# Writing out the batches of a fused attention and FFN layer, freeing GpSimd's first roots of one wait, and new instruction orders

### What does this kernel compute?

```python
# x: (4, 1024, 256) float32; 16 query heads, 4 key/value heads, head size 16
def attn(x, Wq, bq, Wk, bk, Wv, bv, Wo, bo):
    q, k, v = x @ Wq + bq, x @ Wk + bk, x @ Wv + bv        # split in heads
    xq, xk = _apply_rope(q, cos, sin), _apply_rope(k, cos, sin)   # rounded to bfloat16
    qk = einsum('bhtd,bhsd->bhts', xq, repeat(xk, 4))
    qk = where(causal, qk, -inf)
    a = softmax(qk, axis=-1) * 256 ** (-0.5)
    return einsum('bhts,bhsd->bhtd', a, repeat(v, 4)) @ Wo + bo

def ffn(x, w1, w2, w3):                                    # 256 -> 704 -> 256
    hidden = sigmoid(x @ quantize(w1).T) * (x @ quantize(w2).T)
    return hidden @ quantize(w3).T                         # quantize: -1, 0, 1 by the mean of |w|

x = x + layernorm(attn(layernorm(x)))
x = x + layernorm(ffn(layernorm(x)))
```

### What does the change do?

It does three things. `all_batches` becomes a Python loop, so the four batches are written out one behind the other on each engine and all semaphore values are constants. GpSimd's wait for the rotation tables ahead of its first roots goes (VectorE still waits for them before it uses them). The letter strings of all engines are replaced, and the first batch gets one of its own. The bank table of the maxima is written in another way: with EARLY = 0 it gives the same banks and the same counts as before.

```diff
+EARLY = 0
+def max_banks():
+    table, last = [], {}
+    for n in range(NG * NA):
+        bank = n % 2 if n < NA + EARLY else n % A_BANKS
+        left = last.get(bank, -1) + 1
+        table.append((bank, max(left, NA) if n >= NA else left))
+        last[bank] = n
+    return table
+MAX_BANKS = max_banks()
+FIRST_WIDE = next(n for n in range(NA, NG * NA) if MAX_BANKS[n][0] == A_BANKS - 1)
 def max_bank(g, u, banks=2):
-    if g == 0:
+    if g == 0 and banks > 2:
         return u % banks, u - banks + 1
-    n = (g - 1) * NA + u
-    return n % A_BANKS, NA + max(0, n - A_BANKS + 1)
+    return MAX_BANKS[g * NA + u]
...
 TENSOR_START = ordered((
-    "EEPEPEPEPEPEPEPPoKmmmmmmmWmmmmmmmmmmmmmmmmmmmmmWWmmmmmmmWmWWq"), START_STEPS)
+    "EEPEPEPEPEPEPEPPoKmmmmmmmmmmmmmWWmmmmmmmmmmmmmmmmmmmmmmmWWWWq"), START_STEPS)
+TENSOR_FIRST = ordered((
+    "msmsssmmsmsssmsmsmvssmmQmmsvsmmsssmsssmvvmmmvssmmmstsmsmmsssmvsmmssmmsvsssmmmssvmmssmmssvssmmssqmssv"
...
 TENSOR_WHOLE = ordered((
-    "ssmssmmssmmssmsmvmmsmsssQmsmvsmssmmsssmmvvsmmmvsmsmstmmsssmvsmsmmsssmmvmsmsmssvmsmssmmsssvssmmssqssv"
+    "ssssmsmssmmsmsssmssmvmmQmmvmssmmsssmssmmvvmmssvmmmsstmmsssmmvsmsmmsssmmvmmsssmmvssmmsssvsmssmssqvssm"
...
 VECTOR_START = ordered((
-    "PPRRPPRRPPRRoPPRRzzzmmmmmmmmmmmmmmmmmmmmmmmmmmmmmmmmmmmmi"), START_STEPS)
+    "PPRRPPRRPPRRPoPRRzzzmmmmmmmmmmmmmmmmmmmmmmmmmmmmmmmmmmmmi"), START_STEPS)
...
         def all_batches(eng, body):
-            with eng.Fori(0, NB - 1) as b:
+            for b in range(NB - 1):
                 body(b, b + 1)
             body(NB - 1, None)
...
-                if g == 1 and u == A_BANKS - 1:
+                if U == FIRST_WIDE:
                     pe.wait_ge(z2_ready, FROM + b * NT)
...
-                              "turn_next_max": turn_queries_max}}, TENSOR_LAST if nxt is None else TENSOR_WHOLE, b, nxt)
+                              "turn_next_max": turn_queries_max}}, TENSOR_LAST if nxt is None else TENSOR_FIRST if b == 0 else TENSOR_WHOLE, b, nxt)
...
-            pool.wait_ge(rope_in, 16)
             for h in range(2):
                 mean_x(0, h)
             run_start({"project": rotate}, GPSIMD_START)
```

More of the change, by code:

```diff
@@ L81 @@
     "score": [(g, qd, h) for g in range(NG) for qd in range(NQ) for h in range(GH)],
-    "values": by_group(NQ), "max": [(g, u) for g in range(1, NG) for u in range(NA)], "split": numbered(NG)[1:],
+    "values": by_group(NQ), "max": [(g, u) for g in range(1, NG) for u in range(EARLY if g == 1 else 0, NA)], "split": numbered(NG)[1:],
     "turn_queries": [(2,), (3,)], "turn_queries_max": numbered(NG)[1:], "keep_values": [()],
     "turn_out": by_group(NC), "normal": by_group(NC), "turn_back": by_group(NC, KT),
-    "turn_keys": [()], "max_next": by_group(NA, 1), "split_next": [(0,)], "turn_next_max": [(0,)],
+    "turn_keys": [()], "max_next": by_group(NA, 1) + [(1, u) for u in range(EARLY)], "split_next": [(0,)], "turn_next_max": [(0,)],
     "stats_x": BLOCKS, "mean_x": numbered(NC), "norm_x": BLOCKS, "turn_x": BLOCKS, "project": BLOCKS, "rotated": BLOCKS,
-    "times_wo": BLOCKS, "y_spread": BLOCKS, "y_square": BLOCKS, "y_mean": BLOCKS, "residual": BLOCKS, "add_x": BLOCKS,
+    "keep_v": BLOCKS, "keep_y": BLOCKS, "times_wo": BLOCKS, "y_spread": BLOCKS, "y_square": BLOCKS, "y_mean": BLOCKS, "residual": BLOCKS, "add_x": BLOCKS,
     "x1_spread": BLOCKS, "x1_mean": BLOCKS, "scaled": BLOCKS, "split_x": BLOCKS, "turn_x1": BLOCKS, "lower": BLOCKS,
@@ L90 @@
     "finish": BLOCKS}
+FIRST_STEPS = STEPS | {"max": [(g, u) for g in range(1, NG) for u in range(NA)]}
 START_STEPS = STEPS | {"max": by_group(NA, 1), "split": [(0,)], "turn_queries_max": [(0,)], "total": [()],
-                       "quantise": numbered(3), "turn_weights": numbered(3 * KT), "centre": numbered(KT + 1)}
+                       "quantise": numbered(3), "turn_weights": numbered(3 * KT), "centre": numbered(KT), "bias_out": [()]}
 SCALAR_STEPS = {"values": [(g, qd) for g in range(NG) for qd in ENDS]}
@@ L108 @@
 TENSOR_START = ordered((
-    "EEPEPEPEPEPEPEPPoKmmmmmmmWmmmmmmmmmmmmmmmmmmmmmWWmmmmmmmWmWWq"), START_STEPS)
-TENSOR_WHOLE = ordered((
-    "ssmssmmssmmssmsmvmmsmsssQmsmvsmssmmsssmmvvsmmmvsmsmstmmsssmvsmsmmsssmmvmsmsmssvmsmssmmsssvssmmssqssv"
[L112 to L115, removed]
@@ L116 @@
-TENSOR_LAST = ordered((
[L117 to L121, removed]
-SCALAR_START = ordered((
-    "EEEPEEEEPEPPPPKWWWWWWq"), START_STEPS, SCALAR_STEPS)
+    "EEPEPEPEPEPEPEPPoKmmmmmmmmmmmmmWWmmmmmmmmmmmmmmmmmmmmmmmWWWWq"), START_STEPS)
@@ new lines @@
+TENSOR_FIRST = ordered((
+    "msmsssmmsmsssmsmsmvssmmQmmsvsmmsssmsssmvvmmmvssmmmstsmsmmsssmvsmmssmmsvsssmmmssvmmssmssvssmmmssqmssv"
+    "sssmmmvvsssmmmsssmvsmssmmstssmmsssmsvvvmsmssQsmsmmvsmssmmtsmvsssmmmvmmsssmmssmmssmsssmsmmsssvvqsssvv"
+    "mssmmssmmvssmmssstmmsssvssvsssmmsssmvvsssmmmbmsssvsbmmmstmsssmmvmmsmsmsssmsmmsvmsssmmmsssvsEvsEPsssv"
+    "EqvvPEPsEPsssEPssEPssEssPssPsssvssvvvssstKtsssbvwsMMsswMssswsMMwsMsssvvsssTsMMsssvvssssMMTsssTvvvMTM"
+    "tMGbMOMwMMwGwOMMwGOGOGOTGOTMMTTMMGOGOGMdMMdMOGOMGMOGMMOMdMMdMMddNdd"), FIRST_STEPS)
@@ new lines @@
+TENSOR_WHOLE = ordered((
+    "ssssmsmssmmsmsssmssmvmmQmmvmssmmsssmssmmvvmmssvmmmsstmmsssmmvsmsmmsssmmvmmsssmmvssmmsssvsmssmssqvssm"
+    "mssmsmssmvvmssmmmvsssmmtssmsvsssmmsmsssvvmmsssmmsQsmssmmvmmmssstmmmsssvvmsmmsssvsssmmssvsssmmmqsssvv"
+    "mssmssmvmsssmmmssmstmsssmvvsssmmssmssmvvsssbmmssvmsbmsmtmsmmssmvmssmsmssmmssmmvsssmmmsssvssEvssEPEss"
+    "qvvvssPEsPEPEssPEPssstsEsPssPsssvsssvssvvKtsssbvwssMMwMssswsssMMswMvsssvsssMMssvvTsssssvTssMvsTMMvTt"
+    "MMGbMOMwMMwGwOwGOGOMGTOGTMOMTTMMGOMMGOGMMdMMOMdGMMOGOGMOdMMdMMddNdd"), STEPS)
@@ new lines @@
+TENSOR_LAST = ordered((
+    "ssmsmsssQsssmmmvssmmmssvmssmssssmmmssmvvsmmsmvmmmssstmsmmsssmmvmsmssmmmsvmmsssmmvmsssmmmsvsmssvqsmmv"
+    "sssmssmsmmssvmsssmmmsvmssstsmssmmsssvsmssmmssvmvsssQmmsvmmssmtsmmsssmvmsssmmmsvvssmsmmsssvvssmssmsmq"
+    "vvmssstsmmssmmssvsssmmssvsmmssmmsssmsmsvvmmsssmvmsssmmmbsssmmvmsssmmmsmsmssmvmbmmsssmsvtsssvsssqvvss"
+    "ssssvsssvsssssstsssvvvstssbssswssswssswssswssvvvTssvsTsssTsssssvsssvTvvGtOGbOGwOwwGOwGOGTOTTTGOdGOdG"
+    "OGOGdOGOddddd"), STEPS)
+SCALAR_START = ordered((
+    "EEEEPPEEEEPPPPKWWWWWWq"), START_STEPS, SCALAR_STEPS)
@@ L125 @@
+SCALAR_FIRST = ordered((
+    "ssssssssssssssssssssvQsssssssssssssssssssssssssqssssssssvssssssssssssssssvssQsssssssssssssssssssssqs"
+    "ssssssvssssssssssssssssvsssbsssbssssssssssssssssEsssEssssqEEEsssEsEssssEvsssssssssvsssKbssssssssssss"
+    "ssssTssssssssTssssTvTgbgpgpgpTTggTTpppggppggpgppgpN"), FIRST_STEPS, SCALAR_STEPS)
 SCALAR_WHOLE = ordered((
-    "ssssssssssssssssssssvQssssssssssssssssssssssssssqssssssvsssssssssssssssvssssssQsssssssssssssssssssss"
-    "qssssssvsssssssssssssssvsbssssbsssssssssssssssssssEsssssEvEqEEssssEEssEssssssssssssssvKbssssssssssss"
@@ L128 @@
-    "ssssssTssssssssTssTvTgbpgpggTppggTTTpgpgppggppggppN"), STEPS, SCALAR_STEPS)
+    "sssssssssssssQsssssssvsssssssssssssssssssssssssqsssssssvsssssssssssssssvssssQssssssssssssssssssssssq"
+    "ssssssvssssssssssssssssvssssbsbssssssssssssssssssssEssEssqEEssEEsssvEssssEsssssssssssvKbssssssssssss"
+    "ssssssssTssssTssssTvTbgpggpgTTTpgTppggpgppgpgpggppN"), STEPS, SCALAR_STEPS)
 SCALAR_LAST = ordered((
-    "ssssssssQsssssssssssvsssssssssssssssssssssssssssqsssssssvssssssssssssssssvssssQsssssssssssssssssssss"
@@ L131 @@
-    "ssqvsssssssssssssssssssssvssssssssssssssbsssssbsssssssqssssssvssssssssssssvssssbsssssssssssssTssTsss"
-    "TsssssssssTvggbppggpgpTpgTTTpgpggpgppggpp"), STEPS, SCALAR_STEPS)
+    "ssssssQssssssssssssssssvsssssssssssssssssssssssqssssssssvssssssssssssssssssvsssQssssssssssssssssssss"
+    "ssqvssssssssssssssssssssvsssssssssssssssssbbssssssssssqssssssvssssssssssssvsssbssssssssssssssTsssTss"
+    "sssTssssssTvggbppgpgggTTTpTppgpggpgppggpp"), STEPS, SCALAR_STEPS)
 VECTOR_START = ordered((
-    "PPRRPPRRPPRRoPPRRzzzmmmmmmmmmmmmmmmmmmmmmmmmmmmmmmmmmmmmi"), START_STEPS)
+    "PPRRPPRRPPRRPoPRRzzzmmmmmmmmmmmmmmmmmmmmmmmmmmmmmmmmmmmmi"), START_STEPS)
@@ L136 @@
+VECTOR_FIRST = ordered((
+    "mmmmmmmmmmmmmmmmmmmmmmmtmmmmmnmmAAmmmmmmimmmmmmmAAmmmmmmmtnmmmmBmmmmmmAmmAAmmmmmmmtmmminmAmmBmmmmmmt"
+    "mmmCCmCmmnmmmCmmmmmmmmmmmmmmmmmmtCnCCiPRPRCPRPPRRPPRRPRtntnwyMMZwMryZwyMaZxrXMMrwcyaaZxMMXxrXalxccXl"
+    "MclMMltnMMMgMwyMZMwyraZwyxrXZwagxyrMaZggcrxXXalxcXcMlMclMlggMMgMMMgdMdDDggffMMgMMMgdDMMdfDMMfdDIdDff"
+    "dDdDff"), FIRST_STEPS)
 VECTOR_WHOLE = ordered((
-    "mmmmmmmmmmmmmmmmmmAmmmmmmtmmmmmmmmmAmmmnimmmmmmmmmmmmAmmmmAtmmmnBmmmAAmmmmmmmmAmmmtmmmniAmmmmmmmmmtB"
@@ L138 @@
-    "mmmmmnCmmmCmmCCmmmmmmmmmmmmmmmmmtiCnCCCPRPPRRPPRRPPRPRRtntnwyMZMwryaMZwMxyMZrXMarwacyxZxXMrMXaclxXcl"
-    "MclMMltnMMMgMwMyZMwryaZwxyrZgXawrxyacZggxrXXalxcMXclMclMlggMMggMMMdMdDgDMMgfMfMgMgMdDMMdfDMMfdDIdfDf"
+    "mmmmmmmmmmmmmmmmmmAmmmmmmmtmmmmAmmmmmmnmimmmmmmmmmmmmAAmtmmmnmmmmmmmmmmmmmmmtBAAmAmnmmmimmCmmmmmmmmm"
+    "ACtmmmBmnmCmCmmmmmmmmmmmmmmtmmmmminCCCPCRPPRPRRPPRRPPRRtntnwyMZMwrMyaZwMMxyrXZwMyrZaaxMcXMxrXaclxXcl"
```

(26 more changed lines are left out.)

### What does the profiler show before the change?

One profiled execution on the slowest core, in us unless ns is written; L12 is line 12 of the kernel. 1 busy time (PEld: TensorE's weight loads), 2 busy tenths in 40 slices (PEclk: granted clock), 3 DMA queues, 4 the chain that ended last, 5 costly groups with the idle time before them and its releaser, 6 DMA issues.

```text
span 797.6 us, 16772 instructions
## 1 busy us (share of the span) xinstructions
PE 724.3 (91%) x4678; PEld 338.9 (42%) x4678; DVE 647.3 (81%) x1389; ACT 480.5 (60%) x1030; POOL 250.5 (31%) x441
## 2 busy tenths in 40 slices
PE   2688999999997999999988999999989999999975
PEld 1423344454544344454445344455445433334433
DVE  4997999877986998986988899886998897855654
ACT  3615787777342778857442678867542678777431
POOL 3001023113465031121457222211456321213466
PEclk9878999999999999999999999999999999999989
DMA  6040000001002200001001300001000200000001
GB/s 217 21 138 1 1 2 2 1 1 41 16 7 65 93 1 1 2 2 40 15 1 41 122 2 2 1 2 37 18 2 27 80 1 1 1 2 1 1 15 39
DMA packets 19711, 21.22 MB, mean 27 GB/s; under 512 B 2720, under 2 KB 17312, under 8 KB 19616
## 3 DMA queue, kind: packets, MB, share of 16 engines
q1 hardware_dynamic: 19616, 20.06, 8.3%
HBM read 11.67 MB, written 4.19 MB: 20 GB/s over the span
## 4 chain that ended last, share of the span: by engine, by line
PE 78%; DVE 10%; issue 5%; ACT 2%; POOL 2%; DMA 1%; SPq 0%; DVEq 0%; POOLq 0%; ACTq 0%
PE psF L529 17%; PE psF L506 16%; PE psA L485 15%; PE psF L584 8%; PE psA L421 5%; PE psX L555 4%; DVE pmax L838 3%; PE psA L488 3%; PE psX L539 2%; PE psX L605 2%; PE psA L605 2%; PE psX L427 1%; POOL rt L1008 1%; PE psA L410 1%; PE psX L548 1%
## 5 line engine op out<-in xcount | busy, mean ns | idle before, releaser
L838 DVE TENSOR_REDUCE pmax<-psA 128x4 f32<-128x512 f32 x576 | 365.6, 683 | 43.7 <-PE psA L485 33.1
L692 ACT ACTIVATE probs<-psF 128x512 f32<-128x512 f32 (+3 forms) x768 | 328.5, 493 | 118.7 <-PE psF L506 115.6
L485 PE MATMUL psA<-kpad,qta 128*128 128x512 bf16 x576 | 200.0, 389 | 8.7 <-DVE pmax L838 4.6
L506 PE MATMUL psF<-qtb,kpad 128*128 128x512 bf16 (+3 forms) x768 | 196.9, 331 | 9.2 <-issue 6.3
L1039 POOL TENSOR_SCALAR_AFFINE_SELECT probs<-probs 128x512 f32<-128x512 f32 x128 | 82.1, 642 | 379.0 <-ACT probs L692 378.9
L506 PEld LDWEIGHTS psF<-qtb,kpad 128*128 128x128 bf16 x768 | 69.4, 98 | 134.7 <-ACT probs L692 75.4
L529 PE MATMUL psF<-probs,vones 128*32 128x512 f32 (+3 forms) x1152 | 117.0, 496 | 0.0
L485 PEld LDWEIGHTS psA<-kpad,qta 128*128 128x128 bf16 x576 | 55.2, 99 | 92.8 <-DVE pmax L838 54.3
L1056 POOL TENSOR_TENSOR probs<-gt,probs 128x512 f16<-128x512 f32 x48 | 55.2, 1160 | 42.4 <-ACT probs L729 42.4
L1008 POOL TENSOR_TENSOR rt<-ve,neghalf 128x1 f32<-128x1 f32 (+1 forms) x104 | 62.0, 596 | 8.6
L719 ACT ACTIVATE sg<-psF 128x512 f32<-128x512 f32 x48 | 28.1, 593 | 50.7 <-PE psF L584 50.7
(11 more groups left out here) (96 smaller groups left out, 753.2 us busy)
## 6 DMA issues: line engine op xcount, KB each, us to landing
x_pre<-in_L_attn_x SPq DMA_DIRECT2D x8, 512.0 KB, 4.0
kpad<-ktall SPq DMA_DIRECT2D x64, 64.0 KB, 2.0
x_res<-in_L_attn_x SPq DMA_DIRECT2D x4, 1024.0 KB, 8.0
out<-outb SPq DMA_DIRECT2D x32, 128.0 KB, 1.7
probs<-in_L_ffn_w SPq DMA_DIRECT2D x2, 640.0 KB, 7.4
probs<-in_L_ffn_w SPq DMA_DIRECT2D x1, 704.0 KB, 9.3
wqkv<-in_L_attn_Wq SPq DMA_DIRECT2D x1, 256.0 KB, 4.7
wo<-in_L_attn_Wo SPq DMA_DIRECT2D x1, 256.0 KB, 8.4
```

What stands on the lines that cost most here:

```text
L485: mm = nc.tensor.matmul(psA[:, bank, :], qta[:, g % 2, qi * P:(qi + 1) * P], kpad[:, g, :, j * P:(j + 1) * P], start=True, stop=(j < qi))
L506: nc.tensor.matmul(psF[:, U % S_BANKS, 0:CH - skip], kpad[:, g, h, j * P:(j + 1) * P], qtb[:, g % 2, c * CH + skip:(c + 1) * CH], start=Tr ...
L692: nc.scalar.activation(probs[:, Q % RING, h, 0:n], psF[:, U % S_BANKS, 0:n], ACT.Exp).then_inc(exp_done, 1)
L838: nc.vector.tensor_reduce(pmax[:, qi, :, j], psA[:, max_bank(g, u, banks)[0], :].rearrange("p (h k) -> p h k", h=GH), AX.X, ALU.max).then_ ...
```

### How fast was the old version?

| | |
|---|---|
| median of 3 runs | 798.0 us |
| the profiled execution | 800.27 us |
| its span | 797.6 us |
| PE (TensorE) busy | 724.3 us, 91% |
| DVE (VectorE) busy | 647.3 us, 81% |
| ACT (ScalarE) busy | 480.5 us, 60% |
| POOL (GpSimd) busy | 250.5 us, 31% |
| chain that ended last | PE 78%, DVE 10%, issue 5% |

### What was expected?

The prediction took TensorE to bound the kernel almost everywhere, with gains only in its holes: 798.0 - 4 (start) - 6.3 (loop holes) - 1 (clock) - 2 (orders) gives about 785 us, range 777 to 791 us.

### Did it help?

The kernel needs nearly the same time, 0.45% less.

The kernel takes 794.21 us (median of 18 runs, 792.88 to 797.01) against 797.9 us before (18 runs, 794.69 to 800.36). The ratio is 0.9955, with a 95% interval of 0.9944 to 0.9966: faster, by 3.7 us, where 13 us were forecast and the range ended at 791 us. The profiled execution took 795.0 us with a span of 793.2 us.

A forecast was written before the change was run, and what follows sets the result against it.

The forecast's parts named there:

- a win of 2 us: Small remaining waits for VectorE's results around the FFN: the new orders fill some, cannot shorten full stretches; 2 us won.
- The way to the slower side: Scores or maxima ordered ahead of buffers VectorE has not freed give TensorE new holes; about 803 us, chance of slower 0.03.
- sixteen groups: Groups of heads where TensorE has no hole now: some of 3 to 4 us lost per group, sixteen such groups.
- two holes of 3.1 and 3.2 us: Ends of the first two loop rounds: TensorE waits only for the loop's jump; written out, both go, for 6.3 us.
- The clock term: First stretch at a loop round's end, granted clock 0.91: with the hole smaller, perhaps 1 us comes back.
- The start: Without GpSimd's wait for rotation tables, normalised x comes about 4.5 us sooner; projections wait for the last bias; about 4 us won.
- nothing behind it: In the start, nothing behind the last bias takes the 4 us back, since VectorE's maxima only move forward.
- the 11.3 us without the orders: The forecast gains of 4 us at the start, 6.3 us for the loop holes and 1 us for the clock.

### Why was the prediction wrong?

The prediction said about 785 us, with 777 to 791 us; the kernel takes 794.2 us against 797.9 us. The direction was right, the size was not: 3.7 us instead of 13 us.

**The main cause of the small gain** is the new order of work at the end of the first batch, which takes back about half of what the other edits win. With the old order in the first batch alone the changed kernel took 789.3 us. With the old order only from the next batch's projections on (about 150 us) it took 790.4 us, and with only that end new 794.3 us: 3.9 us, and the whole loss. The prediction gave the new orders a win of 2 us, because they could fill small waits and could not shorten the stretches where TensorE is full. That step failed. An order can make a full stretch longer. In the profiled kernel with only the end new, TensorE is busy for 2.0 us longer and idle for 1.75 us longer between 150 us and the opening of batch 1. Its scores wait for exponentials (1.0 us in three pieces), its maxima for VectorE (0.8 us), an FFN product for the gate (0.5 us) and values for a mask (0.3 us), none of which the old end has in that stretch. Behind two of its waits, near 222 us, the granted clock falls to the level of 1.2 GHz in both profiled kernels that have this end, and in none of the six others, which costs 1.7 us more. Why the clock falls with this end and not with the old one, which has holes near there too, stays open. The new orders elsewhere do nothing that can be measured: with the loop written out, the wait gone and all old orders the kernel took 790.2 us, against the 789.3 us with new orders everywhere but in the first batch.

**The way to the slower side.** The prediction also named how the orders could cost time: buffers that are not free, and holes where TensorE had none. The 0.8 us that the maxima wait for VectorE are of this kind, in one stretch and not in sixteen; the clock, which took more, was not in it. Its 803 us do not follow from its own figures: 3 to 4 us in each of sixteen groups are 48 to 64 us, and 803 us stand for about 1 us in each.

**The loop's jump.** The prediction priced two holes of 3.1 and 3.2 us on TensorE at 6.3 us, and 1 us for the clock behind the first. Written out alone, with all else as before, the kernel took 790.8 us against 798.6 us: 7.8 us, and 5.8 to 9.0 us by the interval. This step was right in mechanism and nearly in size. The holes were the loop's jump on TensorE, 4.1 to 4.3 us each of the two times it was taken and 83 ns where the loop ended. In the profiled executions the two rounds became 3.5 and 3.1 us shorter. The clock term was partly luck: in the kernel before the clock was 0.74 in the second 5 us behind the first hole, which cost 0.7 us, but it stayed at 1.00 behind the second hole, and behind both holes of the kernel that kept the loop and lost only GpSimd's wait.

**The start.** The prediction took 4 us from the removed wait of GpSimd and saw nothing behind it that would take it back. Removed alone it gave 796.4 us against 798.6 us, 2.2 us, and 0.6 us on top of the written-out batches, too little to tell from nothing in those runs. The normalised x came 4.6 us sooner, as said. Two things then stood behind it. The last bias let the projections begin at 12.1 us and not at 11.1 us, 3.0 us sooner than before. And ScalarE waited 2.67 us for the FFN weights, whose sum stands between two copies of x in its order, and TensorE waited 1.23 us for the copy behind. Behind the last projection 0.8 us of the lead was left. It was 2.3 us when the first scores could begin, since TensorE's clock between 40 and 60 us was higher in this execution than in that of before; that this comes of the edit is not shown. The failed step is "nothing behind it": I had looked for the next input of the projections and not for the next input of every engine on the path.

**The sum.** Of the forecast 13 us, the 11.3 us without the orders came out as 8.4 us (798.6 - 790.2), which would have lain within the range. The orders, put at 2 us of gain, cost some 4 us.

### What carries over to other kernels?

A loop's jump on the busiest engine is worth looking up in its sequencer's rows: if the time stands there, writing out the loop returns it. A clock that fell behind such a hole is no sure gain, as it may not fall there in the next execution. An order of instructions is no detail to be booked as a small gain: replaced alone, for one part of one batch, it decided about half of the result, so it should be measured by itself before it goes in with other edits. When a wait at the start is removed, list the next arrival on every engine on the path, since the transfers do not come sooner with it, and follow the lead to the end of the start, not only to its first step.

### What was not expected of the hardware?

The same loop's jump took 4.1 to 4.3 us on TensorE and 55 to 63 ns on VectorE. The granted clock fell in the middle of a dense kernel: with the new end TensorE was idle 0.84 and 1.02 us (0.86 and 1.02 us in the kernel after the change) in the 3 us ahead of the fall near 222 us, and it fell in both profiled executions. With the old end, holes of much the same sum near the same place (TensorE busy 2.07 of the 4 us from 218 us in the kernel before) left it at 1.00 in six of six. And behind holes of 3.1, 3.2, 3.1 and 2.7 us at the loop's jumps it fell once in four.
